# Edge passes by windows of 128 nodes that begin at every multiple of 64, with a new list of steps

**Profile.** The page is one execution under the profiler, slowest core; times in us unless marked ns, Lnnn a source line. Parts: engine busy times, 40 slices in busy tenths (PEclk is TensorE's granted clock), DMA queues, the critical chain, the costliest instruction groups (busy, mean ns, idle before and its releaser), DMA issues. The chain is left out here.

```text
span 3297.8 us, 60027 instructions
## 1 busy us (share of the span) xinstructions
PE 2795.2 (85%) x12466; PEld 2165.3 (66%) x12467; DVE 2066.8 (63%) x4062; ACT 1394.4 (42%) x2979; POOL 1126.9 (34%) x1257
## 2 busy tenths in 40 slices
PE   4857777774799599999997999999998996869798
PEld 2734455442455377777775888888886885647587
DVE  6467677777788854353422666666669995975511
ACT  1012322220788333433342444444449994855322
POOL 2066677662111200000000666666650003840033
PEclk9988799996899799999998999999998998989889
DMA  1498899994777400000001777777750114033243
GB/s 52 142 318 266 250 288 310 283 280 121 238 221 219 150 1 1 9 8 1 9 8 68 216 214 214 214 214 213 216 170 25 48 37 158 1 123 108 84 162 133
DMA packets 259680, 477.40 MB, mean 145 GB/s; under 512 B 31340, under 2 KB 148020, under 8 KB 258156
## 3 DMA queue, kind: packets, MB, share of 16 engines
q1 hardware_dynamic: 198510, 282.91, 27.4%
q0 software_dynamic: 61056, 193.06, 18.9%
HBM read 376.68 MB, written 100.16 MB: 145 GB/s over the span
## 5 line engine op out<-in xcount | busy, mean ns | idle before, releaser
L1754 PE MATMUL bank<-conv_w,conv_eT 128*128 128x256 f32 x2544 | 586.2, 380 | 3.6 <-DMA conv_eT<-in_edges 3.6
L1754 PEld LDWEIGHTS bank<-conv_w,conv_eT 128*128 128x128 f32 x2544 | 470.2, 191 | 60.0 <-DMA conv_eT<-in_edges 4.4
L1690 POOL DMA_INDIRECT conv_h<-table_h,conv_ix x424 | 414.1, 977 | 239.0 <-issue 124.6
L625 POOL DMA_INDIRECT x<-table_qv,scores_ix x324 | 306.4, 946 | 297.4 <-ACT scores_ix L533 209.2
L1456 ACT ACTIVATE area<-bank,nodes_bi,nodes_sc 128x320 f32<-128x320 f32 x320 | 197.5, 617 | 373.9 <-PE bank L1373 373.9
L647 PE MATMUL bank<-scores_k,scores_hotT 128*128 x864 | 268.4, 439 | 55.5 <-issue 43.5
L1604 DVE SCALAR_TENSOR_TENSOR x<-bank,nodes_w,x 128x256 f32<-128x256 f32 x200 | 96.6, 484 | 319.8 <-PE bank L1382 319.7
L1712 DVE TENSOR_TENSOR conv_msg<-bank,conv_h 128x512 f32<-128x512 f32 x212 | 146.6, 691 | 206.9 <-PE bank L1754 206.9
L1232 PE MATMUL bank<-attend_pv,attend_hot 128*128 128x260 f32 x864 | 240.1, 404 | 37.9 <-DVE attend_pv L1213 19.3
L533 ACT ACTIVATE scores_ix<-src 128x2 int32 x216 | 43.9, 203 | 508.3 <-DVE scores_qk L801 426.6
L647 PEld LDWEIGHTS bank<-scores_k,scores_hotT 128*128 128x128 f32 x864 | 171.7, 215 | 116.5 <-issue 93.0
(11 more groups left out here) (461 smaller groups left out, 5670.4 us busy)
## 6 DMA issues: line engine op xcount, KB each, us to landing
conv_eT<-in_edges SPq DMA_DIRECT2D x212, 384.0 KB
attend_v<-edge_v SPq DMA_DIRECT2D x216, 256.0 KB, 3.0
edge_v<-x SPq DMA_DIRECT2D x162, 256.0 KB
edge_v<-scores_qv SPq DMA_DIRECT2D x54, 256.0 KB
hidden_rows<-top_wide SPq DMA_DIRECT2D x25, 512.0 KB, 3.3
projected<-spline_hst SPq DMA_DIRECT2D x10, 960.0 KB, 4.4
ball_hT<-projected SPq DMA_DIRECT2D x5, 1920.0 KB, 19.1
top_wd<-in_top_wd SPq DMA_DIRECT2D x8, 1024.0 KB, 13.8
```

What stands on the lines that cost most here:

```text
L625: nc.gpsimd.indirect_dma_start(out=qv(u)[:, g - u * G, :], out_offset=None, in_=m.d_qv, in_offset=bass.IndirectOffsetOnAxis(ap=ix[:, g:g + ...
L1690: nc.gpsimd.indirect_dma_start(out=h[:, u, g, :], out_offset=None, in_=m.d_h, in_offset=bass.IndirectOffsetOnAxis(ap=ix[:, u * G + g:u * G ...
L1754: mm = nc.tensor.matmul(banks[u][:, g * F:(g + 1) * F], eT[:, u, g, c], w[:, c], start=False, stop=c == EC - 1, skip_group_check=True)
```

**Old kernel.**

| what | value |
| --- | --- |
| time, median of 3 runs | 3301.72 us (3301.05 to 3307.94) |
| the profiled execution: time, span | 3299.54 us, 3297.8 us |
| TensorE matmul busy | 2795.2 us (85%) |
| VectorE busy | 2066.8 us (63%) |
| ScalarE busy | 1394.4 us (42%) |
| GpSimd busy | 1126.9 us (34%) |
| moved by DMA | 477.40 MB, mean 145 GB/s |

**Task.**

```python
dst = minimum((3125 * uniform(50000) ** 2.0).astype(int32), 49999)
o = argsort(dst, stable=True); src, dst = src[o], dst[o]
...
# L0: attention of each node over its incoming edges, 4 heads of 64
e = einsum('ehd,ehd->eh', q[src], k[dst]) * scale
m = segment_max(e, dst); ex = exp(e - m[dst])
sa = ex / segment_sum(ex, dst)[dst]
agg = segment_sum(sa[:, :, None] * v[src], dst)
# beside it, on the same nodes: a linear attention ("mix"), context = softmax(k)^T v
...
# L1: edge convolution
msg = (edge_attr @ W_edge.T + b_edge) * (x @ W_node.T + b_node)[row]
agg = segment_sum(msg, col, num_segments=n)      # then splines, another mix, experts
```

**Modification.** A step now takes a window of 128 nodes and one pair of edge tiles. There are 49 windows (SLOTS): 25 that are the node tiles, and 24 that begin 64 nodes later, in the middle between two node tiles. Each of the 198 pairs of edge tiles has as many steps as its nodes, counted in blocks of 64, need windows of two blocks: one for one or two blocks. The list is made from the lowest and the highest node of each pair with other operations, has 4992 places in the place of 4960, and goes through a DMA to DRAM and back. The keys are copied once more for the shifted windows (half on ScalarE, half on VectorE), the sums have 49 parts, and after the attention and after the convolution the 24 shifted parts are added to the 25 tiles. In the scores pass TensorE and VectorE keep the words of the list in registers from step to step; two waits of VectorE go. SECOND handles four mix tiles in a round of 8 steps, in the place of three, and has 6 rounds in the place of 8. Buffers are moved within SBUF, x is loaded again in the nodes' stage and not in the attention, the node numbers are 16-bit integers, and the convolution has two buffers `fine` in the place of four.

```diff
@@ -31,21 +32,23 @@
 ET += -ET % ROW_TILES
 EP = ET * P
 NOWHERE = 1 << 20
-PACK = 9
-assert ET <= 1 << PACK and G == 2 and UN == 4
+SLOTS = 2 * NT - 1
+SLOT_BITS = 6
+assert SLOTS <= 1 << SLOT_BITS and ROW_TILES == 2 * G and G == 2 and UN == 4
 LINE_BITS = 3
 LINE = 1 << LINE_BITS
 LINES = 64
 LINE_WIDE = (LINE + 1) * P
 assert LINES * LINE >= ET and LINES * 2 == P and NP < 1 << 16
 RING = 8
-FRONTS = 3
+FRONTS = 4
 FIRST, HIDE, SECOND, THIRD = TU, TU, NT // FRONTS, TU
 FOLD = FIRST + HIDE + SECOND
 MIXED = FOLD + 1 + THIRD
 FEWEST = {UN: 2, RING: MIXED + 2}
 assert SECOND * FRONTS + 1 == NT
...
-STEPS = (NT * -(-ET // G) // RING + 2) * RING
+STEPS = -(-(NT * -(-ET // G) + 2 * RING) // P) * P
+assert STEPS % RING == 0 and STEPS <= NP * 2
...
+                dve.wait_ge(pairs, 16)
+                c(nc.vector.tensor_copy(rows_f[:], rows_i[:]))
+                c(nc.vector.tensor_reduce(ends[:, 0], rows_f[:], AX.X, ALU.min))
+                c(nc.vector.tensor_reduce(ends[:, 1], rows_f[:], AX.X, ALU.max))
+                c(nc.vector.tensor_scalar(ends_i[:], ends[:], float(N - 1), None, ALU.min))
+                c(nc.vector.tensor_scalar(block_i[:], ends_i[:], 6, None, ALU.arith_shift_right))
+                c(nc.vector.tensor_scalar(tile_i[:], ends_i[:, 0], 7, None, ALU.arith_shift_right))
+                c(nc.vector.tensor_copy(block[:], block_i[:]))
+                c(nc.vector.tensor_copy(tile[:], tile_i[:]))
+                c(nc.vector.tensor_tensor(apart[:], block[:, 1], block[:, 0], ALU.subtract))
+                c(nc.vector.tensor_scalar(many_i[:], apart[:], 2.0, None, ALU.add))
+                c(nc.vector.tensor_scalar(many_i[:], many_i[:], 1, None, ALU.arith_shift_right))
+                c(nc.vector.tensor_copy(count[:], many_i[:]))
+                c(nc.vector.tensor_scalar(slot[:], block[:, 0], float(NT), None, ALU.mult))
+                c(nc.vector.scalar_tensor_tensor(slot[:], tile[:], 1.0 - 2 * NT, slot[:], ALU.mult, ALU.add))
+                c(nc.vector.tensor_tensor(sums[:, 0:1], count[:, 0:1], count[:, 1:2], ALU.add))
+                c(nc.vector.scalar_tensor_tensor(sums[:, 1:2], slot[:, 1:2], -float(G << SLOT_BITS), count[:, 1:2], ALU.add, ALU.add))
+                dve.sem_inc(tables, 1)
...
+                dve.wait_ge(added, 1)
+                c(nc.vector.tensor_copy(seen[:], banks[0][0:R, 0:2]))
+                c(nc.vector.tensor_tensor(begin[:], seen[:, 0:1], count[:, 0:1], ALU.add))
+                c(nc.vector.tensor_tensor(change[:, 0:1], slot[:, 0:1], seen[:, 1:2], ALU.subtract))
+                dve.wait_ge(made, 5)
+                for k, first in enumerate((seen[:, 0:1], begin[:])):
+                    c(nc.vector.tensor_scalar(begun[:, k], number, first, None, ALU.is_ge))
+                dve.sem_inc(tables, 1)
...
-                nc.vector.tensor_tensor(same[:], tile_of[:].unsqueeze(1).to_broadcast([P, NT, ET]),
-                                        tile_no[:].unsqueeze(2).to_broadcast([P, NT, ET]), ALU.is_equal).then_inc(tables, 1)
...
-                dve.wait_ge(turned, 7)
-                c(nc.vector.tensor_copy(columns[:], banks[4][0:NT, 0:2]))
-                c(nc.vector.tensor_scalar(begun, number[:], columns[:, 0:1], None, ALU.is_ge))
-                dve.sem_inc(tables, 1)
-                for j in range(PARTS):
-                    w = min(STEPS, (j + 1) * 512) - j * 512
-                    dve.wait_ge(lines, j + 1)
-                    c(nc.vector.scalar_tensor_tensor(packed[:, j % 2, 0:w], number[0:1, part(j)], float(G),
-                                                     banks[5 + j % 3][0:1, 0:w], ALU.mult, ALU.add))
-                    dve.sem_inc(used, 1)
-                    c(nc.vector.tensor_scalar(m.steps[:, part(j)], packed[:, j % 2, 0:w],
-                                              float(((NT - 1) << PACK) + ET - G), None, ALU.min))
...
+                dve.wait_ge(numbered, 2)
+                c(nc.vector.tensor_scalar(m.node[0:HALF, NT:SLOTS], m.node[0:HALF, 0:NT - 1], float(P), None, ALU.add))
+                c(nc.vector.tensor_copy(m.node[HALF:P, NT:SLOTS], m.node[HALF:P, 0:NT - 1]))
+                dve.wait_ge(listed, 1)
+                c(nc.vector.scalar_tensor_tensor(packed[:], banks[2][:, 0:COLS], 1.0, place[:], ALU.mult, ALU.add))
+                c(nc.vector.tensor_scalar(words[:], packed[:], float(((ET - G) << SLOT_BITS) + (N - 1) // P), None, ALU.min))
+                dve.sem_inc(worded, 1)
...
+                pe.wait_ge(made, 3)
                 pe.wait_ge(tables, 1)
-                for c in range(ROW_TILES):
-                    for t in range(NT):
-                        mm = nc.tensor.matmul(banks[0][0:R, c * NT + t:c * NT + t + 1], same[:, t, c * R:(c + 1) * R], one[:],
-                                              start=True, stop=True)
-                mm.then_inc(turned, 1)
+                nc.tensor.matmul(banks[0][0:R, 0:1], before[:], sums[:, 0:1], start=True, stop=True)
+                nc.tensor.matmul(banks[0][0:R, 1:2], next_to[:], sums[:, 1:2], start=True, stop=True)
+                nc.tensor.matmul(banks[1][0:1, 0:1], sums[0:R - 1, 0:1], one[0:R - 1], start=True, stop=True).then_inc(added, 1)
                 pe.wait_ge(tables, 2)
-                for k in range(2):
-                    nc.tensor.transpose(banks[1 + k][0:ALL, 0:R], most[:, k], m.ident[0:R, 0:R]).then_inc(turned, 1)
-                pe.wait_ge(tables, 3)
-                for k in range(2):
-                    nc.tensor.matmul(banks[3][0:1, k * ALL:(k + 1) * ALL], peak[:, k:k + 1], m.ident[0:ALL, 0:ALL],
-                                     start=True, stop=True).then_inc(turned, 1)
-                pe.wait_ge(tables, 4)
-                for k in range(2):
-                    nc.tensor.matmul(banks[4][0:NT, k:k + 1], work[:, (5, 7)[k]], work[:, 3, 0:1],
-                                     start=True, stop=True).then_inc(turned, 1)
-                pe.wait_ge(tables, 5)
-                for j in range(PARTS):
-                    w = min(STEPS, (j + 1) * 512) - j * 512
-                    if j >= 3:
-                        pe.wait_ge(used, j - 2)
-                    nc.tensor.matmul(banks[5 + j % 3][0:1, 0:w], columns[:, 1:2], begun[:, part(j)],
-                                     start=True, stop=True).then_inc(lines, 1)
+                for k in range(COLS):
+                    for g in range(G):
+                        mm = nc.tensor.matmul(banks[2][:, k:k + 1], begun[:, g, k * P:(k + 1) * P], change[:, g:g + 1],
+                                              start=g == 0, stop=g == G - 1)
+                mm.then_inc(listed, 1)
...
+                sp.wait_ge(worded, 1)
+                sp.dma_start(m.d_steps.rearrange("o (p c) -> (o p) c", p=P), words[:]).then_inc(steps_kept, 16)
+                sp.wait_ge(steps_kept, 16)
+                sp.dma_start(m.steps, m.d_steps).then_inc(steps_kept, 16)
...
+def window(eng, v):
+    return eng.snap(eng.bass.s_assert_within(v & ((1 << SLOT_BITS) - 1), 0, SLOTS - 1,
+                                             skip_runtime_bounds_check_because="the steps are made of windows that exist"))
...
                 for u in range(RING):
                     sources(0, u)
+                act.wait_ge(k_loaded, 16)
+                nc.scalar.activation(k[0:P // 2, NT:SLOTS], k[0:P // 2, 1:NT], ACT.Copy).then_inc(k_spread, 1)
...
-                        if u in (2, 4, 6):
-                            keep_front(n * FRONTS + (u // 2 - 1), u // 2 - 1)
-                        if u in (0, 2, 4):
+                        if u in (2, 4, 6, 7):
+                            keep_front(n * FRONTS + ((u + 1) // 2 - 1), (u + 1) // 2 - 1)
+                        if u % 2 == 0:
                             take_tile(n * FRONTS + u // 2)
...
+                def step(r, u, words):
+
+                    keys(r, u, words[u])
+                    words.append(word_at(pe, m, r * RING + (u + UN - 1)))
                     if u + UN - 1 < RING:
-                        spread_out(r, u + UN - 1)
+                        spread_out(r, u + UN - 1, words[-1])
                     else:
-                        spread_out(r + 1, u + UN - 1 - RING)
+                        spread_out(r + 1, u + UN - 1 - RING, words[-1])
...
+                carried = [pe.alloc_register(f"scores_pe{j}") for j in range(UN - 1)]
+
+                def words_here():
+                    return [pe.snap(x) for x in carried]
+
+                def carry(words):
+                    for x, word in zip(carried, words[RING:]):
+                        pe.reg_mov(x, word)
...
+                pe.wait_ge(k_spread, 2)
                 with pe.Fori(0, FIRST) as r:
+                    words = words_here()
                     for u in range(RING):
-                        step(r, u)
+                        step(r, u, words)
                         if u % 2:
                             project(r, u // 2)
+                    carry(words)
...
```

(141 more changed lines are left out.)

275 lines of the change are left out of this document (133 added, 142 removed).

**Forecast.** Each edge pass pays by the step: scores bound by DMA, attention near 90% on TensorE and VectorE, convolution by TensorE. Gains 43 + 19 + 49 + 26 + 4 = 141 us, 33 given back, 108 less: 3194 us, between 3168 and 3218.

**Effect.** The kernel now needs 4.5% less time.

The kernel takes 3151.97 us (median of 4 runs, 3149.29 to 3159.7) where it took 3302.93 us (3301.05 to 3307.94): a ratio of 0.9545, 95% interval 0.9524 to 0.9565. The prediction was 3194 us, between 3168 and 3218: the direction was right, and the gain was 151 us where 108 had been forecast.

A forecast was written before the change was run, and what follows sets the result against it.

The forecast's parts named there:

- 16 steps fewer in each pass, 43 + 19 + 49 = 111 us: Three edge passes: each loses 16 steps, saving 43 us in scores, 19 in attention and 49 in the convolution.
- The list of steps done 26 us earlier: Start of the kernel: the list, which ended at 60 us behind a serial chain, takes an estimated 34, so 26 less.
- Adding the shifted parts, 28 us with nothing beside them: End of attention and of convolution: two VectorE additions of 7 us each, 14 us twice, 28 in all added.
- The list's words carried in registers in the scores pass, 4 us: Scores pass: carried words shorten VectorE's and TensorE's gaps, but DMA is the limit there, so only 4 us gained.
- Four tiles of the linear attention in a round of 8 steps, not three, should fit into TensorE's idle time: Scores pass: the fourth mix tile a round should fit into TensorE's idle quarter; no cost counted in the sum.
- another way: Scores pass: the fourth mix tile may stretch the rounds, costing 10 us or so; no chance of its own given.
- Copying the keys once more 3 us, loading x again 2 us: Spreading the keys delays the scores pass's first step by about 3 us; reloading x costs maybe 2.
- Slower, if pairs of edge tiles often needed two windows: Edge passes, strongest rival: steps would not fall, list gains 26, 33 is paid, ending at 3309 us; slower had 0.02.

**Why the gain was larger than predicted.**

The main cause of the gain is the number of steps. Each of the three edge passes runs 16 steps fewer (216, 216 and 212 before; 200, 200 and 196 after), because a pair of edge tiles never spans more than two blocks of 64 nodes and so is in one step alone. With the old number of rounds put back into the changed kernel (27 of 8 steps and 53 of 4, where it has 25 and 49), and with the edges that only fill the last tiles naming different source rows and not all row 0, the kernel took 3254.0 us; with only these rows changed it took 3147.85. That is 106 of the 151 us, of which scores 36, attention 18 and convolution 49 by the traces. The rest is mainly a shorter list of steps (32 us) and a faster step of the scores pass (about 31), less the addition of the shifted parts (26).

Point by point:

- **16 steps fewer in each pass, 43 + 19 + 49 = 111 us.** Right in number, and nearly in price: 106 us measured. The scores pass has the largest error, 36 us where 43 were forecast: 2.69 us a step was read from a stretch with a break of 5.9 us in it, and without that break a step took 2.57. The 16 steps were measured at the end of the pass; the stretch that really lost them went from 164 to 119 us.
- **The list of steps done 26 us earlier.** Right in kind: the layer norm begins at 28.4 us and not at 60.5, 32 us less. The estimate of 34 us for the end of the new list was too high; its 78 matmuls took 2.2 us and its way to DRAM and back 4 us.
- **Adding the shifted parts, 28 us with nothing beside them.** Right: four additions of 6.6 us, 26.4 in all, and both times the next stage's work began only behind them.
- **The list's words carried in registers in the scores pass, 4 us, as "DMA is the limit there". This is the step that failed.** The scores pass ended 76 us shorter where 44 had been forecast. With the words read anew at each use the changed kernel takes 3174.9 us, 22 us more, nearly all of it in that pass; with the three waits of VectorE put back that the change removed it takes 3161.14, about 9 more, a size that is loose as its interval overlaps that of the changed kernel. Taken together, if they add up, that is 31 us (both at once was not tried), against the 4 forecast; the stretches that kept their steps became 35 us shorter, so some 4 stay unexplained. The forecast took a DMA share of 0.95 for a limit, and that was not what held the pass back: in the first 40 steps the pass moved 296 GB/s at a share of 0.94 before, and 306 at 0.95 after, and with the words read anew, the bytes being the same, it fell back to 301. The page of the kernel before had a sign of it: of its 82 us slices in that pass, five have the DMA digit 9, and they moved between 280 and 318 GB/s. What set the pace lay in the engines' own chain: VectorE's four operations of a step (2.02 us together), TensorE's matmuls, for which VectorE still waited 60 us of the pass after the change, and the register work and waits between operations. In the first 40 steps a step went from 2.72 to 2.42 us; with the words read anew it took 2.56, with the waits back 2.49. The words show between VectorE's multiplication and its comparison, which start 0.81 us apart before, 0.60 after and 0.76 with the words read anew. The waits show between the addition of a score and the next multiplication, where nothing lies between them: 0.24 us before, 0.17 after, 0.23 with the waits back. How much is TensorE's reading and how much VectorE's was not separated. Nor was the part of the granted TensorE clock, which was 0.97 before, 1.00 after, 0.98 with the words read anew and 0.97 with the waits back.
- **Four tiles of the linear attention in a round of 8 steps, not three, should fit into TensorE's idle time.** Not quite: with three tiles a round a step of that stretch takes 2.33 us, with four 2.49, so the fourth costs some 8 us there, about the 10 that the prediction named as another way. It spares two rounds of that stretch, so that the pass can end after 25. With three tiles and the 26 rounds that these need, the kernel took 37 us more, of which some 20 by estimate are the slow gathers of one row in the added round.
- **Copying the keys once more 3 us, loading x again 2 us.** The first score came 28.9 us after the pass began and not 26.8, so 2 us for the keys. Moving the load of x gave and took: the attention's first matmul started 10 us into its stage and not 17, since the stage's rows no longer stand behind 3.2 MB of x, while the nodes' stage took 9 us more in this trace and 5 to 7 in those of the six variants of the changed kernel. Neither was tried alone, so the load of x as the cause is argued from the traces.
- **Slower, if pairs of edge tiles often needed two windows.** None does: the convolution's 2352 matmuls, 12 a step, are 196 steps for the 196 pairs that hold edges.

The Trainium skill, on the page "Perfetto Trace Analysis" under "Identifying the Most-Contended Engine", says to judge DMA by the throughput against the memory's and not by occupancy, as sixteen engines make occupancy misleading. The trace agrees: the share stood at 0.94 to 0.96 at 296, 301, 306 and 311 GB/s, and at 0.97 with 225.

**What to carry to other kernels.**

When the work is a loop over a list, first count the items and price one from the loop's own rows, between its breaks: that part of the forecast held within 5%. Before calling DMA the limit, look for a stretch of the same loop that moves more bytes a microsecond, and look at whether the slowest compute engine has small gaps of "issue" in many steps; if it has, taking register reads and fulfilled waits out of its stream pays even at a DMA share of 0.95. And let padding name different rows, not all the same one.

**What the hardware showed that was not expected.**

- **Gathers of one row are slow.** With 16 steps added to each pass and all 128 partitions of the filling gathers reading row 0, the last 40 steps of the scores pass took 118.7 us at a DMA share of 0.97 and 225 GB/s; with different rows 87.7 us at 306 GB/s. The whole kernel went from 3301.2 to 3254.0 us.
- **A wait that is already fulfilled is not always free.** Three a step, put back on VectorE, made the scores pass of 200 steps 8.6 us longer in the trace. Only the one ahead of the multiplication shows, by 0.07 us a step in the first 40 steps; behind the waits ahead of the comparison and the reduction these start as early as without (0.60 and 0.40 us behind the operation before). The kernel's time, 9 us more, has an interval that overlaps.
- **A copy on VectorE holds up GpSimd.** In the changed kernel GpSimd's issue of a gather takes 0.95 us, and 3.69 where VectorE copies the keys within SBUF:

```profile
146.76 0.95 POOL L613 DMA_INDIRECT scores_qv<-table_qv,scores_ix  x1 [0.30 <-issue]
...
147.50 3.39 DVE L802 COPY sums<-sums 64x6144 f32<-64x6144 f32 x1 [15.78 <-DMA sums<-table_k]
148.02 3.69 POOL L613 DMA_INDIRECT area<-table_qv,scores_ix  x1 [0.31 <-issue]
```

The gather's issue starts within the copy and ends 0.8 us behind it. It happens once in the pass and takes 2.7 us more than another issue. The Trainium skill, on the page "SBUF — State Buffer" under "SBUF: two separate sides", calls the port pair that VectorE and GpSimd share an exclusive lock, held for the whole instruction, so that such a copy keeps GpSimd from writing the descriptors of its DMAs. The trace agrees, by these rows.
